# Wide self-attention in halves of eight heads, with three fp32r products for each fp32 product

### What does this kernel compute?

```python
def _L1_attn_ref(x, wq, wk, wv, wo, q_norm_w, k_norm_w, rope_cos, rope_sin):
    q = (x @ wq.T).reshape(Bx, Tx, N_HEADS, D_HEAD).transpose(0, 2, 1, 3)   # 16 heads of 128
    k = (x @ wk.T).reshape(Bx, Tx, N_HEADS, D_HEAD).transpose(0, 2, 1, 3)
    v = (x @ wv.T).reshape(Bx, Tx, N_HEADS, D_HEAD).transpose(0, 2, 1, 3)
    q = apply_rope(rmsnorm(q, q_norm_w), rope_cos, rope_sin)
    k = apply_rope(rmsnorm(k, k_norm_w), rope_cos, rope_sin)
    scores = jnp.einsum('bhtd,bhsd->bhts', q, k) * scale
    scores = LOGIT_SOFTCAP * jnp.tanh(scores / LOGIT_SOFTCAP)
    scores = jnp.where(mask[None, None], -jnp.inf, scores)                  # causal
    attn = jax.nn.softmax(scores, axis=-1)
    out = jnp.einsum('bhts,bhsd->bhtd', attn, v)
    return out.transpose(0, 2, 1, 3).reshape(Bx, Tx, N_HEADS * D_HEAD) @ wo.T

x = x + _L1_attn_ref(_layernorm(x, axis=-1), ...)
```

### What does the change do?

The 16 heads are worked on in two halves of eight, so there are 64 slots in place of 32 rounds, and the second half of a tile follows its first in the pipeline. A projection chunk and the output product now use fp32r: every operand is split into a high part (a copy rounded to fp32r) and a low part (the rest, by a subtraction on VectorE), and each fp32 product becomes three, high by high, high by low and low by high. The weights are split once, in the first two slots; x is split for every tile and the values for every half. The values' products alternate between the two batches of a tile, which lie in partitions 0 to 63 and 64 to 127, and write two banks. Queries and keys are scaled in place, the mask and the reciprocals are also written in place, and one of the two tiles of squares lies in PSUM. Buffers and semaphores are renamed accordingly, and the array of router logits is allocated only where it is used.

```diff
             def chunk(q, c):
...
-                for k in range(KT):
-                    mm = pe.matmul(ps_chunk[c % 2][:, :], xT[q.parity][:, k, :], w_qkv[:, k, c * CHUNK:(c + 1) * CHUNK],
-                                   start=(k == 0), stop=(k == 1))
+                cols = chunk_columns(q.half, c)
+                hi, lo = x_hi[q.parity], x_lo[q.parity]
+                terms = [(x, w, k) for k in range(KT) for x, w in ((hi, w_hi), (hi, w_lo), (lo, w_hi))]
+                for i, (x, w, k) in enumerate(terms):
+                    mm = pe.matmul(ps_chunk[c % 2][:, :], x[:, k, :], w[:, k, cols],
+                                   start=(i == 0), stop=(i == len(terms) - 1))
                 mm.then_inc(chunk_filled, 1)
...
-            def values(q, c):
-                part, b = divmod(c, 2)
...
-                for h in range(8 * part, 8 * part + 8):
-                    mm = pe.matmul(slot[:, (h - 8 * part) * N:(h - 8 * part + 1) * N], vv[q.parity][t, h, :], pn[t, h, :],
-                                   start=True, stop=True)
-                mm.then_inc(heads_filled, 1)
+            def values(q):
+                unit = q.r - 2
+                pe.wait_ge(pn_ready, unit + 1)
+                pe.wait_ge(t_freed, 4 * (unit + 1) + 4 if q.scores else 4 * unit + 4)
+                for h in range(D_G):
+                    for b in two:
+                        t = slice(64 * b, 64 * b + 64)
+                        mm = pe.matmul(ps_heads[b][:, h * N:(h + 1) * N], vv[q.half][t, h, :], pn[t, h, :],
+                                       start=True, stop=True)
+                        if h == D_G - 1:
+                            mm.then_inc(o_filled, 1)
...
             def output(q):
...
-                for h in range(D_H):
-                    mm = pe.matmul(ps_one[:, 0:E], oT[:, h, :], w_out[:, h, :], start=(h == 0), stop=(h == D_H - 1))
-                mm.then_inc(one_filled, 1)
+                pe.wait_ge(o_freed, 2 * unit + 2)
+                for i in two:
+                    terms = [(o, w, h) for h in range(4 * i, 4 * i + 4)
+                             for o, w in ((o_hi, wo_hi), (o_hi, wo_lo), (o_lo, wo_hi))]
+                    for n, (o, w, h) in enumerate(terms):
+                        mm = pe.matmul(ps_y[:, 0:E], o[:, h, :], w[:, D_G * q.half + h, :],
+                                       start=(q.half == 0 and i == 0 and n == 0),
+                                       stop=(q.half == 1 and i == 1 and n == len(terms) - 1))
+                mm.then_inc(y_filled, 1)
...
+            def work(q):
+                if q.scores:
+                    turn_heads(q.r - 1, 2)
+                if q.projects:
+                    chunk(q, 0)
+                if q.scores:
+                    turn_heads(q.r - 1, 3)
+                if q.projects:
+                    chunk(q, 1)
+                if q.scores:
+                    scores(q.r - 1)
+                if q.finishes:
+                    values(q)
+                if q.projects:
+                    chunk(q, 2)
+                if q.more:
+                    turn_x(q.tile + 1)
+                if q.scores:
+                    sums(q.r - 1)
+                if q.projects:
+                    chunk(q, 3)
+                if q.finishes:
+                    output(q)
+                if q.projects:
+                    turn_heads(q.r, 0)
+                    chunk(q, 4)
+                    turn_heads(q.r, 1)
+                    chunk(q, 5)
+            slots(pe, work)
...
+            def split_w(c):
+                act.wait_ge(w_loaded[c], 16)
+                act.activation(w_hi[:, :, order[c]], w_raw[:, :, order[c]], ACT.Copy).then_inc(w_hi_ready, 1)
...
+                if q.scores:
+                    bounded(q.r - 1)
+                if q.finishes:
+                    high_values(q.r - 2, 0)
+                if q.scores:
+                    exponentials(q.r - 1)
+                if q.finishes:
+                    high_values(q.r - 2, 1)
+                if q.projects:
+                    keep_chunk(q, 2)
...
+            def mask(unit):
+                pool.wait_ge(ex_ready, unit + 1)
+                pool.tensor_tensor(ex[:, :, :], ex[:, :, :], causal[:, :].unsqueeze(1).to_broadcast([P, D_G, N]),
+                                   ALU.mult).then_inc(pm_ready, 1)
...
+            def low_values(unit, i):
+                dve.wait_ge(o_hi_ready, 2 * unit + i + 1)
+                t = slice(N * i, N * i + N)
+                dve.tensor_tensor(o_lo[:, :, t], ps_heads[i][:, :].rearrange("p (h t) -> p h t", h=D_G),
+                                  o_hi[:, :, t].bitcast(F32), ALU.subtract).then_inc(o_freed, 1)
...
+            def work(q):
+                if q.projects:
+                    sum_squares(q, 0)
+                    sum_squares(q, 1)
+                    scale_heads(q, 0)
                 if q.finishes:
...
+                    low_values(q.r - 2, 0)
+                if q.projects:
+                    scale_heads(q, 1)
                 if q.finishes:
...
+                    low_values(q.r - 2, 1)
...
+                if q.projects:
+                    sum_squares(q, 2)
+                if q.more:
+                    rest_of_x(q.tile + 1, 1 - q.parity)
+                if q.scores:
+                    reciprocals(q.r - 1)
+                if q.projects:
+                    scale_heads(q, 2)
+                    sum_squares(q, 3)
+                if q.scores:
+                    divide(q.r - 1)
+                if q.projects:
+                    scale_heads(q, 3)
+                if q.finishes and q.half == 1:
+                    residual(q)
```

More of the change, by code:

```diff
@@ L1873, with chunk_columns, __init__, slots @@
 CHUNK = 512
[L1874 to L1891, removed]
+D_G = D_H // 2
+QK_CHUNKS = 4
+CHUNKS = 6
+D_SLOTS = 2 * TILES
+def chunk_columns(half, c):
+    kind, part = divmod(c, 2)
+    first = (kind * D_H + half * D_G) * D_D + part * CHUNK
+    return slice(first, first + CHUNK)
+class Slot:
+    def __init__(self, body, s):
+        self.body, self.s, self.r = body, s, 4 * body + s
+        self.half, self.parity = s % 2, s // 2
+        self.tile = 2 * body + s // 2
+        known = isinstance(body, int)
+        self.known = known
+        self.projects = not known or self.r < D_SLOTS
+        self.scores = not known or 1 <= self.r <= D_SLOTS
+        self.finishes = not known or self.r >= 2
+        self.more = self.half == 1 and (not known or self.tile + 1 < TILES)
+def slots(eng, work):
+    for s in range(4):
+        work(Slot(0, s))
+    with eng.Fori(1, D_SLOTS // 4 - 1) as i:
+        for s in range(4):
+            work(Slot(i, s))
+    for s in range(4):
+        work(Slot(D_SLOTS // 4 - 1, s))
+    for s in range(2):
+        work(Slot(D_SLOTS // 4, s))
 def wide_attention_stage(core):
@@ L1916, in wide_attention_stage @@
         xn = sb("xn", [P, E])
-        xT = [sb(f"xT{v}", [P, KT, P]) for v in two]
+        x_hi, x_lo = [[sb(f"x_{n}{v}", [P, KT, P], F32R) for v in two] for n in ("hi", "lo")]
         raw = [sb(f"raw{v}", [P, 4, D_D]) for v in range(4)]
-        sq = [sb(f"sq{v}", [P, 4, D_D]) for v in two]
         ss = [sb(f"ss{v}", [P, 4]) for v in two]
@@ L1922, in wide_attention_stage @@
         rr = [sb(f"rr{v}", [P, 4]) for v in two]
[L1923 to L1930, removed]
+        vv = [sb(f"vv{v}", [P, D_G, D_D]) for v in two]
+        qkT = sb("qkT", [P, 2 * D_G, P])
+        ex = sb("ex", [P, D_G, N])
@@ L1931, in wide_attention_stage @@
+        pn = sb("pn", [P, D_G, N])
+        o_hi, o_lo = [sb(f"o_{n}", [P, D_G, P], F32R) for n in ("hi", "lo")]
         ps_chunk = [ps(f"ps_chunk{v}", [P, 512]) for v in two]
         ps_heads = [ps(f"ps_heads{v}", [P, 512]) for v in two]
-        ps_sd = [ps(f"ps_sd{v}", [P, 8, N]) for v in two]
-        ps_one = ps("ps_one", [P, 512])
+        ps_sd = ps("ps_sd", [P, D_G, N])
+        ps_x = ps("ps_x", [P, 512])
+        ps_y = ps("ps_y", [P, 512])
+        sq = [sb("sq0", [P, 4, D_D]), ps("sq1", [P, 4, D_D])]
@@ L1941, in wide_attention_stage @@
[L1941 to L1980, removed]
+        xn_ready, x_filled, x_hi_ready, x_ready = [sem(x) for x in ("xn_ready", "x_filled", "x_hi_ready", "x_ready")]
+        chunk_filled, chunk_freed, squared, ss_ready, ms_ready, rr_ready, qk_ready = [sem(x) for x in (
+            "chunk_filled", "chunk_freed", "squared", "ss_ready", "ms_ready", "rr_ready", "qk_ready")]
@@ L1982, in wide_attention_stage @@
+        wo_loaded = [sem(f"wo_loaded{v}") for v in two]
+        w_hi_ready, w_ready, wo_hi_ready, wo_ready = [sem(x) for x in ("w_hi_ready", "w_ready", "wo_hi_ready", "wo_ready")]
         block = s.block()
-        w_qkv_in = d["L1a_w_qkv"].rearrange("(k p) n -> p k n", p=P)
+        w_in = d["L1a_w_qkv"].rearrange("(k p) n -> p k n", p=P)
+        wo_in = d["L1a_w_out"].rearrange("(h p) n -> p h n", p=P)
         loads = [(cos_in[:, :], d["L1a_cos"]), (sin_in[:, :], d["L1a_sin"]), (norm_w[:, :], d["L1a_norm_w"]),
```

(235 more changed lines are left out.)

149 lines of the change are left out of this document (57 added, 92 removed).

### What does the profiler show before the change?

How to read it: one execution, slowest core, us unless ns; L and a number is a source line. 1 busy time by engine, 2 the same in 40 slices (tenths; PEclk the granted TensorE clock), 3 DMA queues, 4 the chain that set the end, 5 groups by cost and what they waited for, 6 DMA issues and landing times. The chain is left out here.

```text
span 4188.9 us, 77300 instructions
## 1 busy us (share of the span) xinstructions
PE 3578.6 (85%) x25621; PEld 2449.9 (58%) x25622; DVE 2172.1 (52%) x3687; ACT 1701.6 (41%) x3254; POOL 1324.8 (32%) x2363
## 2 busy tenths in 40 slices
PE   5888688888793796999999999999979898879584
PEld 3665455555493563566666666666665555548574
DVE  6888577777436443444444444444436656652212
ACT  2444355555410113455455455455524444442110
POOL 1222233333100342222222222222227666650213
PEclk8788689989797556999999999999969989989787
DMA  1000122222101334000000000000002222212134
GB/s 52 0 0 0 34 60 59 62 60 59 51 28 53 79 92 148 1 0 0 0 0 0 0 0 0 0 0 0 1 23 63 59 58 57 59 49 80 44 129 132
DMA packets 145025, 166.61 MB, mean 40 GB/s; under 512 B 32418, under 2 KB 109870, under 8 KB 144928
## 3 DMA queue, kind: packets, MB, share of 16 engines
q1 hardware_dynamic: 136208, 145.53, 12.2%
q0 software_dynamic: 8720, 19.81, 1.7%
HBM read 67.05 MB, written 27.00 MB: 22 GB/s over the span
## 5 line engine op out<-in xcount | busy, mean ns | idle before, releaser
L2016 PE MATMUL d_ps_chunk<-d_w_qkv,d_xT 128*128 128x512 f32 x1536 | 714.1, 599 | 0.6 <-ACT d_xT L2099 0.6
L2218 DVE TENSOR_REDUCE d_ss<-d_sq 128x4 f32<-128x512 f32 x256 | 175.4, 685 | 766.3 <-ACT d_sq L2120 766.3
L2016 PEld LDWEIGHTS d_ps_chunk<-d_w_qkv,d_xT 128*128 128x128 f32 x1536 | 275.9, 191 | 258.0 <-issue 251.4
L1131 POOL TENSOR_SCALAR_AFFINE_SELECT e_pT<-e_pT 128x128 f32<-128x128 f32 (+1 forms) x1024 | 325.4, 354 | 187.4 <-ACT e_pT L1038 175.6
L2180 POOL TENSOR_SCALAR d_ms<-d_ss 128x4 f32<-128x4 f32 x256 | 49.4, 193 | 996.1 <-DVE d_qk L2226 626.2
L1038 ACT ACTIVATE b_pT<-b_ps_sT 128x1024 f32<-128x1024 f32 x256 | 262.0, 1023 | 215.7 <-PE b_ps_sT L936 215.7
L2116 ACT ACTIVATE d_raw<-d_ps_chunk 128x512 f32<-128x512 f32 x256 | 152.9, 597 | 426.3 <-PE d_ps_chunk L2016 425.8
L1038 ACT ACTIVATE e_pT<-e_ps_sT 128x768 f32<-128x768 f32 x256 | 207.4, 810 | 272.1 <-PE e_ps_sT L936 271.9
L1209 DVE TENSOR_REDUCE b_mx<-b_ps_scores 128x4 fp32r<-128x1024 f32 x256 | 303.1, 1221 | 16.6 <-PE b_ps_scores L918 12.4
L2056 PEld LDWEIGHTS d_ps_heads<-d_pn,d_vv 64*128 64x128 f32 x2048 | 245.5, 195 | 98.2 <-issue 73.3
L1209 DVE TENSOR_REDUCE e_mx<-e_ps_scores 128x4 fp32r<-128x768 f32 x256 | 240.3, 957 | 107.1 <-PE e_ps_scores L918 98.9
(11 more groups left out here) (299 smaller groups left out, 7049.2 us busy)
## 6 DMA issues: line engine op xcount, KB each, us to landing
b_qk<-b_parts SPq DMA_DIRECT2D x384, 64.0 KB, 2.1
e_qk<-e_parts SPq DMA_DIRECT2D x384, 64.0 KB, 2.1
e_w_gu<-in_moe_w_gu SPq DMA_DIRECT2D x32, 352.0 KB
moe_rows<-s_rows SPq DMA_DIRECT2D x64, 128.0 KB, 2.0
d_w_qkv<-in_L1a_w_qkv SPq DMA_DIRECT2D x12, 512.0 KB, 9.4
e_w_gu<-in_moe_w_gu SPq DMA_DIRECT2D x8, 768.0 KB
e_w_down<-in_moe_w_down SPq DMA_DIRECT2D x32, 176.0 KB
x_rows<-in_x SPq DMA_DIRECT2D x8, 512.0 KB, 7.3
```

The source lines that it names most:

```text
L1131: cut = pool.affine_select(cols, cols, [[0, 2], [step, count]], ALU.is_ge, 0.0, base=64 if (half, first) == (0, 0) else 0, channel_multipl ...
L2016: mm = pe.matmul(ps_chunk[c % 2][:, :], xT[q.parity][:, k, :], w_qkv[:, k, c * CHUNK:(c + 1) * CHUNK], start=(k == 0), stop=(k == 1))
L2218: dve.tensor_reduce(ss[c % 2][:, :], sq[c % 2][:, :, :], AX.X, ALU.add).then_inc(ss_ready, 1)
```

### What were the times without the change?

| | |
|---|---|
| time before, median of 3 | 4182.68 us (4172.45 to 4183.47) |
| profiled execution | 4190.87 us, span 4188.9 us |
| TensorE (PE) busy | 3578.6 us, 85% of the span |
| VectorE, ScalarE, GpSimd busy | 2172.1, 1701.6, 1324.8 us |
| stretch 1500 to 2850 us, nearly all stage d: PE, DVE, ACT, POOL busy | 1287.27, 583.09, 656.11, 378.23 us of 1350.00 |
| granted TensorE clock in that stretch | 0.95 of full speed |

### What happened to the run time?

Run time went down by 3.7%.

The changed kernel takes 4022.92 us (median of 3, 4013.41 to 4042.64) against 4182.68 us: 0.963 of the time before (95% interval 0.957 to 0.970), faster by about 160 us. The profiled execution took 4013.41 us, the shortest of the three.

A forecast was written before the change was run, and what follows sets the result against it. TensorE was taken to bound the attention stage, busy for 1287 of 1350 us. Terms of -178 - 57 - 50 + 110 + 10 = -165 us gave about 4020 us, between 3920 and 4140; faster 0.8, same 0.04, slower 0.16.

The forecast's parts named there:

- An fp32r product at half an fp32 record: Attention stage, TensorE: an fp32r product takes 232 ns in the projection, 111 ns in the output; three cost 1.5 records, not two.
- the weight load hidden behind it: TensorE's fp32r products: weight loads are thought hidden, the second of a pair starting some 170 ns after the first.
- The rival, a load in the open: Weight load not hidden behind an fp32r product: a chunk of six takes 1.9 us, about 4350 us in all; slower 0.16.
- The terms of 178 us for the projection and 57 us for the output: Attention stage: a quarter less TensorE time, about 178 us from the projection's 714 and 57 us from the output's 229.
- The 50 us for the values: Values' products, alternating between two halves of the rows and two banks: an estimated 50 us of 263 given back.
- The 110 us for the waits: Each half's chain before the sums, about 3.1 us against a 1.4 us chunk: TensorE waits some 1.7 us, 64 halves.
- The 10 us for splitting the weights: Start of the stage: splitting the weights adds about 10 us.

### Why was the prediction right, and where its terms were not?

The prediction was 4020 us and the kernel took 4022.92. **The main cause of the outcome** is TensorE's own work: per tile of 128 rows its products got shorter by 9.2 us, 4.1 in the projection, 1.2 in the output and 3.9 in the values, and 4.4 us of that were given back, 3.4 in new waits and 1.0 at half clock. A tile went from 44.7 to 39.7 us.

That the products set the pace was tried on two of the three. With the projection's chunks put back to fp32 the kernel took 4096.16 us, 73 us more, and 107 us more where the new waits had been taken away first. The values' old order, all of one batch and then all of the other, cost 1.8 us a tile at full clock in the kernel without those waits. In the changed kernel it took 4070.47 us, but there the longer products only took the place of waits (2.8 us a tile for 3.4), and the 48 us go with a clock that fell to half twice in every tile. The output's 1.2 us a tile is read from the timeline; no run put the output back, and none took the halves of eight heads without fp32r. That the waits give part back is shown: with VectorE normalising x earlier and ScalarE computing exp earlier, and no product changed, the kernel took 3892.06 us, 131 us less.

- **An fp32r product at half an fp32 record, and the weight load hidden behind it: right.** Products of 512 columns start 0.23 us apart and those of 256 columns 0.12, as forecast (0.232 and 0.111). The rival, a load in the open with 0.27 us for 384 columns and 4350 us in all, is out.
- **The terms of 178 us for the projection and 57 us for the output: too large.** They took the busy time of an fp32 record, 465 ns for the projection, as its pace. That time includes the tails of records that nothing of the same line overlaps; in the timeline a chunk took 1.72 us, 430 ns a record, and takes 1.38. That gives 12 x 0.34 x 32 = 131 us, and the output 1.2 x 32 = 38 us.
- **The 50 us for the values: too small.** In the changed kernel, where the products alternate between the two halves of the rows, 16 products take 1.93 us in place of 3.9, 125 us in all. The order alone makes 1.4 us of those 1.9 a half: with all of one batch first they took 3.32 us. That order changes row halves and banks together, so no run shows which of the two does it, and the other 0.5 us are open. The Trainium skill, "TensorEngine Tiling (Array Packing)", section "Key Properties", says that different tiles of the array can load weights and multiply in parallel; the trace agrees, with 0.060 us a record when the two halves alternate and 0.104 when they don't.
- **The 110 us for the waits: the size was near, the reason half wrong.** I put 1.7 us in each half down to tanh, copy, exp and mask. In the first half that chain is indeed waited for, 1.05 us. In the second half 2.43 us are waited for because VectorE normalises the next x only after the low parts of the values. With that moved ahead, the wait of the second half fell to 0.83 us, now for the mask, and the time by 76 us, the half clock's share included. The half clock, 1.0 us a tile, was not in the sum at all. Together this came to 4.4 us a tile, 141 us.
- **The 10 us for splitting the weights: a guess, near what the trace shows.** The prediction works it out from no row. At the start of the stage TensorE waits 6.4 us for the low parts of the weights and 3.8 us for that of the first x; no run took the splitting away.

So the mechanism was right in the main, and that the total came within 3 us is luck, since errors cancelled: 235 us forecast for projection and output were 169, 50 us for the values were 125, and 120 us of losses were about 150.

### What carries over to other kernels?

Read a product's pace from the starts in the timeline, not from busy time over count, before multiplying it out. When the engine that sets the pace gets faster, walk through the order of the other engines' programs for what each of its next instructions needs: here two places in program order, without any work removed, were worth 131 us, nearly as much as the change itself. Test such a part as the order of the values after the waits are gone: with the waits there, its 2.8 us a tile of longer products only took the place of 3.4 us of waiting. And read the granted clock of the same stretch in both kernels before a difference is put down to the products: the 48 us of that test were, by the account above, the clock's.

### What did the runs show of the hardware?

- **The clock fell without idle time.** The rows have two paces for an fp32r product of 512 columns, 0.23 and 0.43 us; the Trainium skill, "TensorE: Matmul & The Clock Gate", section "What's actually happening", names two levels, 2.4 and 1.2 GHz, and that agrees: the granted clock in these traces is full or half and nothing between. In the changed kernel the slow pace comes, in 18 of 29 tiles, behind 3.0 us of scores and values, a chunk, and a wait of 2.43 us; with that wait at 0.83 us the clock was full from 1700 to 2800 us. But with all values of one batch before the other's it came twice in every tile with no wait longer than 0.3 us, behind 4.4 us of scores and values, with TensorE busy for 1087 of 1100 us. Whether it is the smallness of those products was not tried by itself.
- **VectorE and GpSimd in each other's way.** The scaling of a chunk takes 0.69 us, but 1.77 when it starts 0.05 us behind GpSimd's mask. Between 1700 and 2800 us all 56 scalings that meet a mask take 1.77 us, and the 166 that meet none 0.66 to 0.70 (start us, length us, the kernel after):

```profile
2218.99 0.69 DVE L2282 TENSOR_TENSOR d_raw<-d_raw,d_rr 128x512 f32<-128x512 f32 x1
...
2221.53 1.27 POOL L2218 TENSOR_TENSOR d_ex<-d_ex,d_causal 128x512 f32<-128x512 f32 x1 [0.71 <-ACT d_ex L2169]
2221.58 1.77 DVE L2282 TENSOR_TENSOR d_raw<-d_raw,d_rr 128x512 f32<-128x512 f32 x1
```

  The mask ends at 2222.80 and the scaling 0.55 us later. The Trainium skill, "SBUF — State Buffer", section "Who interferes with whom", says that a VectorE instruction with two inputs in SBUF and a GpSimd instruction that reads SBUF exclude each other, and that the later one waits; the trace agrees to within the 0.14 us by which 0.55 falls short of a whole 0.69. In the second half these 1.1 us lie on VectorE's way to the normalised x, so they should be part of the 2.43 us of that wait; no run took them away alone.
